# Folded weights and a turned matrix behind the second linear layer, and all residual products in front of it

### What is the reference?

```python
# x: (32, 256, 128), adj: (256, 256)
x = layernorm(x + L0(x, adj))   # spectral product, LN, masked attention of 4 heads, GELU MLP
x = layernorm(x + L1(x, adj))   # A_hat @ x @ W1.T, batch norm over all of the batch, ReLU, @ W2.T, batch norm
x = layernorm(x + L2(x, adj))   # masked attention, then the refinement below
x = layernorm(x + L3(x, adj))   # two graph layers, then LSTMs over windows of 1 to 4 nodes

# L1
h = relu(batchnorm(agg @ W1.T + b1));  out = batchnorm(h @ W2.T + b2)
# L2
refined = attn @ (x @ Wv + bv) @ Wo + bo + x
out = refined + gamma * (adj @ refined - refined) * is_parent      # one matrix G, used turned: GT
# L3, first layer
h = relu(adj @ (x @ Wg0 + bg0))                                     # AggBias = (row sums of adj) * bg0
```

### What was edited?

The products that fold the weights, and the transposes of the refinement matrix G, go behind the last chunk of the second linear layer, into banks 3 and 0. ScalarE copies them out ahead of `z` instead of VectorE in the preamble. Only the product for `b1g` stays in the preamble. All four residual products `x` stand in front of the second linear layer: two ahead of the wait for the statistics and two behind it. G is built in the memory of `GT`, and `BvSpread` in that of `bvo`.

```diff
--- before.py
+++ after.py
@@ -187,7 +187,7 @@
 
 
 ORDER_D = {
-    "PE": [("zt", 0), ("zt", 1), ("x", 2), ("zt", 2), ("x", 3), ("yt", 0), ("zt", 3), ("yt", 1), ("qk", 0),
+    "PE": [("zt", 0), ("zt", 1), ("zt", 2), ("yt", 0), ("zt", 3), ("yt", 1), ("qk", 0),
         ("qk", 1), ("yt", 2), ("s", 0), ("qk", 2), ("yt", 3), ("s", 1), ("v", 0), ("qk", 3), ("s", 2), ("p", 0),
         ("v", 1), ("v", 2), ("s", 3), ("p", 1), ("pv", 0), ("v", 3), ("p", 2), ("pv", 1), ("pv", 2), ("p", 3),
         ("g", 0), ("pv", 3), ("g", 1), ("g", 2), ("g", 3), ("a0", 0), ("a0", 1), ("u0", 0), ("a0", 2), ("u0", 1),
@@ -319,6 +319,7 @@
         cs = sb("cs", [P, 1])
         Wvo = sb("Wvo", [P, D])
         bvo = sb("bvo", [P, D])
+        G, BvSpread = GT, bvo
         AggBias = sb("AggBias", [P, N])
         bl = sb("bl", [P, SKIP * GATES])
         eps = sb("eps", [P, 2 * J])
@@ -372,9 +373,7 @@
 
             Yt = [sb(f"Yt{i}", [P, 2, J, D], scope=sp_) for i in range(2)]
             Ah = sb("Ah", [P, J, N], scope=sp_)
-            G = sb("G", [P, J, N], scope=sp_)
             prod = sb("prod", [P, J, N], scope=sp_)
-            BvSpread = sb("BvSpread", [P, P], scope=sp_)
         PTs = [sb(f"PTs{i}", [P, J, HEADS, N], scope=sa) for i in range(2)]
 
         def tiles(name, dt=F32):
@@ -429,6 +428,7 @@
         Ob, Hb = bank[6], bank[7]
 
         C = bank[4:4 + OWN]
+        Fold, TurnedG = bank[3], bank[0]
         Tot, Turned = Wb
 
 
@@ -437,7 +437,7 @@
         s_adj, s_const, s_eye = sem("s_adj"), sem("s_const"), sem("s_eye")
         s_sq, s_sqe, s_part, s_tot = sem("s_sq"), sem("s_sqe"), sem("s_part"), sem("s_tot")
         s_upper = sem("s_upper")
-        s_deg, s_turned, s_read = sem("s_deg"), sem("s_turned"), sem("s_read")
+        s_deg, s_read = sem("s_deg"), sem("s_read")
 
         s_mats, POWER, NORM, AHAT, REFINE = sem("s_mats"), J, {}, 0, 0
         for n_, k in enumerate(NORMALISED):
@@ -445,9 +445,10 @@
         AHAT, REFINE = NORM[NORMALISED[0]] + 1, NORM[NORMALISED[0]] + 2
         SCALE = NORM[NORMALISED[-1]] + 1
 
-        TURN_AH, TURN_G = NORMALISED[0] + 2, NORMALISED[1] + 2
-        SQUARED = [[(J + 1) * k + m + 1 + (k >= TURN_AH) + (k >= TURN_G) for m in range(J + 1)]
-                   for k in range(SQUARINGS)]
+        TURN_AH = NORMALISED[0] + 2
+        SQUARED = [[(J + 1) * k + m + 1 + (k >= TURN_AH) for m in range(J + 1)] for k in range(SQUARINGS)]
+
+        FOLD_B1, FOLD_REST, FOLD_G = 1, 2, 3
         s_wc, s_xt = sem("s_wc"), [sem(f"s_xt{i}") for i in range(len(XT_GROUPS) - 1)]
         pre = sems("pre", ["wc", "y", "u", "yt", "U", "wm", "fold"])
         xin_in = [sem(f"xin_in{i}") for i in range(RING)]
@@ -865,6 +866,12 @@
 
             for a_, z_ in PIECES:
                 aff(a_, z_)
+            a.wait_ge(pre["fold"], FOLD_REST)
+            a.activation(Wvo[:], Fold[:, 0:P], ACT.Copy)
+            a.activation(bvo[:], Fold[:, P:2 * P], ACT.Copy)
+            a.activation(AggBias[:], Fold[:, N:2 * N], ACT.Copy, scale=col["L3_gnn_bg0"][:, 0:1])
+            a.wait_ge(pre["fold"], FOLD_G)
+            a.activation(GT[:], TurnedG[:].rearrange("p (j n) -> p j n", j=J), ACT.Copy)
             a.wait_ge(bnorm, SC_O)
 
             def z(b):
@@ -930,21 +937,25 @@
         def _(pt):
             pt.wait_ge(s_eye, 8)
 
-            def turn_matrix(bk, m):
+            def turn_matrix(bk, m, done):
                 for c in range(J):
                     for j in range(J):
                         mm = pt.transpose(bk[:, c * N + j * P:c * N + (j + 1) * P], m[:, j, c * P:(c + 1) * P], ident[:])
-                mm.then_inc(s_sq, 1)
+                mm.then_inc(done, 1)
+
+            def folded_bias():
+
+                for c in range(HC):
+                    mm = pt.matmul(Pb[1][:, N + c:N + c + 1], W1[:, c * P:(c + 1) * P], col["L0_gnn_b2"][:],
+                                   start=True, stop=True)
+                mm.then_inc(pre["fold"], 1)
 
             def folded_weights():
 
-                pt.matmul(Pb[1][:, 0:P], w["L2_gnn_WvT"][:], w["L2_gnn_Wo"][:], start=True, stop=True)
-                pt.matmul(Pb[1][:, P:2 * P], BvSpread[:], w["L2_gnn_Wo"][:], start=True, stop=True)
-                for c in range(HC):
-                    pt.matmul(Pb[1][:, N + c:N + c + 1], W1[:, c * P:(c + 1) * P], col["L0_gnn_b2"][:],
-                              start=True, stop=True)
+                pt.matmul(Fold[:, 0:P], w["L2_gnn_WvT"][:], w["L2_gnn_Wo"][:], start=True, stop=True)
+                pt.matmul(Fold[:, P:2 * P], BvSpread[:], w["L2_gnn_Wo"][:], start=True, stop=True)
                 for c in range(J):
-                    mm = pt.matmul(Pb[0][:, 0:N], ones[:], A_T[:, c, :], start=(c == 0), stop=(c == J - 1))
+                    mm = pt.matmul(Fold[:, N:2 * N], ones[:], A_T[:, c, :], start=(c == 0), stop=(c == J - 1))
                 mm.then_inc(pre["fold"], 1)
 
             def times_wc(k, between=None, late=False):
@@ -992,11 +1003,7 @@
                 src = Pw[k % 2]
                 if k == TURN_AH:
                     pt.wait_ge(s_mats, AHAT)
-                    turn_matrix(Turned, Ah)
-                if k == TURN_G:
-                    pt.wait_ge(s_mats, REFINE)
-                    pt.wait_ge(s_turned, 1)
-                    turn_matrix(Turned, G)
+                    turn_matrix(Turned, Ah, s_sq)
                 if k:
                     pt.wait_ge(s_sqe, k)
                 bk = (Sb, Pb)[k % 2]
@@ -1020,7 +1027,7 @@
                 multiply(*pre_turn(k), between=lower, late=k in NORMALISED)
 
             pt.wait_ge(s_sqe, SQUARINGS)
-            folded_weights()
+            folded_bias()
             total(REDUCTIONS - 1, Tot[:, 0:2], part[:, REDUCTIONS - 1, :])
 
             def product(bk, lhs, rhs, n_=P):
@@ -1217,18 +1224,16 @@
 
 
             pt.wait_ge(act["l1"], B)
-            x(0)
+            for b in range(OWN // 2):
+                x(b)
             pt.wait_ge(bnorm, MV_H)
-            x(1)
+            for b in range(OWN // 2, OWN):
+                x(b)
             for c in range(NCH):
                 mm2(c, c % 2)
-
-
-            def later_x(b):
-
-                if b == OWN - 1:
-                    pt.wait_ge(bnorm, MV_O)
-                x(b)
+            folded_weights()
+            pt.wait_ge(B_["ev"], NCH - 1)
+            turn_matrix(TurnedG, G, pre["fold"])
 
             def zt(b):
                 pt.wait_ge(ac["z"], b + 1)
@@ -1341,7 +1346,7 @@
                     mm = pt.transpose(bank[4 * s + 1][:, q * P:(q + 1) * P], windows(s, SKIP, q), ident[:])
                 mm.then_inc(e_[s]["t"], 1)
 
-            own_batches("PE", {"x": later_x, "zt": zt, "yt": yt, "qk": qk2, "v": v2, "s": s2, "p": p2, "pv": pv, "g": gg,
+            own_batches("PE", {"zt": zt, "yt": yt, "qk": qk2, "v": v2, "s": s2, "p": p2, "pv": pv, "g": gg,
                                "u0": u0, "a0": a0, "u1": u1_, "a1": a1})
             by_clock(NU, [(0, gates)])
 
@@ -1426,19 +1431,14 @@
             def scaled_transpose():
                 d.wait_ge(s_sq, SQUARED[TURN_AH][0] - 1)
                 for j in range(J):
-                    e = d.tensor_scalar(AhT[:, j, :], Turned[:, j * N:(j + 1) * N],
-                                        deg[:, 4 * J + j:4 * J + j + 1], None, ALU.mult)
-                    chain(e) if j < J - 1 else e.then_inc(s_turned, 1)
-
-            def transposed_refinement():
-                d.wait_ge(s_sq, SQUARED[TURN_G][0] - 1)
-                chain(d.tensor_copy(GT[:], Turned[:].rearrange("p (j n) -> p j n", j=J)))
+                    chain(d.tensor_scalar(AhT[:, j, :], Turned[:, j * N:(j + 1) * N],
+                                          deg[:, 4 * J + j:4 * J + j + 1], None, ALU.mult))
 
 
             degrees()
             masks()
             chain.sync()
-            others = [(normalised_adjacency, refinement), (scaled_transpose,), (transposed_refinement,)]
+            others = [(normalised_adjacency, refinement), (scaled_transpose,), ()]
             for n_, k in enumerate(NORMALISED):
                 r = n_ + 1
                 d.wait_ge(s_sqe, k)
@@ -1468,11 +1468,8 @@
 
             def folded():
 
-                d.wait_ge(pre["fold"], 1)
-                chain(d.tensor_copy(Wvo[:], Pb[1][:, 0:P]))
-                chain(d.tensor_copy(bvo[:], Pb[1][:, P:2 * P]))
+                d.wait_ge(pre["fold"], FOLD_B1)
                 chain(d.tensor_tensor(b1g[:], col["L0_gnn_b1"][:], Pb[1][:, N:N + HC], ALU.subtract))
-                chain(d.tensor_scalar(AggBias[:], Pb[0][:, 0:N], col["L3_gnn_bg0"][:, 0:1], None, ALU.mult))
 
             def stats(k, u, done):
                 for j in range(J):
```

### Where does the old version spend its time?

One profiled execution on the slowest core, in us unless ns is written; L12 is line 12 of the kernel. 1 busy time (PEld: TensorE's weight loads), 2 busy tenths in 40 slices (PEclk: granted clock), 3 DMA queues, 4 the chain that ended last, 5 costly groups with the idle time before them and its releaser, 6 DMA issues.

```text
span 577.2 us, 13313 instructions; the slowest of 8 cores (572.0 to 577.2 us)
## 1 busy us (share of the span) xinstructions
PE 535.6 (93%) x3987; PEld 433.5 (75%) x3987; DVE 403.4 (70%) x1688; ACT 418.6 (73%) x1184; POOL 259.5 (45%) x520
## 2 busy tenths in 40 slices
PE   4999999889999999999999999999997797999996
PEld 4899987668778768878878778777775544896895
DVE  5422566669879979979978988987868444474466
ACT  2544497788798798888888889789772792437674
POOL 1321463346765665665665554764576000420112
PEclk9999999999999999999999999999999798799999
DMA  8940000011011011011011010010000000001001
GB/s 256 332 143 1 1 3 2 1 37 39 2 39 38 2 38 39 2 37 39 2 39 38 1 39 1 2 38 2 2 1 1 1 1 0 2 27 47 1 1 38
DMA packets 14359, 19.23 MB, mean 33 GB/s; under 512 B 976, under 2 KB 10832, under 8 KB 13648
## 3 DMA queue, kind: packets, MB, share of 16 engines
q1 hardware_dynamic: 14288, 18.38, 10.4%
HBM read 17.33 MB, written 1.05 MB: 32 GB/s over the span
## 4 chain that ended last, share of the span: by engine, by line
PE 64%; ACT 11%; DVE 10%; issue 9%; POOL 5%; POOLq 0%; DVEq 0%; ACTq 0%
PE bank L1207 5%; PE bank L975 5%; PE bank L1086 5%; ACT Ex L787 5%; PE bank L1319 5%; PE bank L1077 4%; PE bank L1007 4%; PE bank L1041 4%; PE bank L1134 4%; PE bank L1028 3%; PE bank L1145 3%; PE bank L1180 3%; PE bank L1104 2%; PE bank L960 2%; PE bank L1033 2%
## 5 line engine op out<-in xcount | busy, mean ns | idle before, releaser
L787 ACT ACTIVATE Ex<-bank,nmax 128x256 f32<-128x256 f32 x256 | 119.2, 487 | 25.3 <-DVE nmax L1530 25.3
L1530 DVE CUSTOM_DVE_ANT_0 bank<-bank,MaskBias 128x256 f32<-128x256 f32 x256 | 100.6, 455 | 24.8 <-PE bank L1077 24.4
L618 POOL TENSOR_TENSOR rs<-ve,nhalf 128x2 f32<-128x2 f32 x104 | 73.5, 707 | 8.2
L1086 PE MATMUL bank<-ident,Ex 128*128 128x128 f32 x512 | 70.2, 274 | 2.7 <-ACT Ex L787 2.7
L800 ACT ACTIVATE PTs<-bank 128x512 f32<-128x512 f32 x128 | 70.8, 649 | 0.9 <-PE bank L1086 0.8
L1086 PEld LDWEIGHTS bank<-ident,Ex 128*128 128x128 f32 x512 | 58.9, 141 | 10.3 <-ACT Ex L787 6.0
L617 POOL TENSOR_TENSOR ve<-mv,eps 128x2 f32<-128x2 f32 x104 | 20.8, 200 | 92.2 <-DVE mv L1482 92.2
L787 ACT ACTIVATION_READ_ACCUMULATOR Ex<-bank,nmax 128x1 f32 x256 | 56.2, 219 | 0.0
L1479 DVE BATCH_NORM_STATS2 bn<-bank 128x6 f32<-128x128 f32 x144 | 35.4, 287 | 18.6 <-PE bank L1116 6.3
L605 POOL TENSOR_TENSOR Hall<-first,Yt 128x512 f32<-128x512 f32 x16 | 20.6, 1286 | 48.0 <-ACT Yt L734 48.0
L628 POOL TENSOR_TENSOR rs<-ve,nhalf 128x2 f32<-128x2 f32 x32 | 22.9, 715 | 36.7 <-DVE ve L1504 36.7
(11 more groups left out here) (253 smaller groups left out, 1349.1 us busy)
## 6 DMA issues: line engine op xcount, KB each, us to landing
Tring<-in_xT SPq DMA_DIRECT2D x16, 256.0 KB, 3.0
Xring<-in_x SPq DMA_DIRECT2D x16, 256.0 KB, 3.5
Hall<-in_xT SPq DMA_DIRECT2D x1, 2048.0 KB, 19.1
weights<-in_weights SPq DMA_DIRECT2D x1, 1152.0 KB, 11.5
Hall<-in_xT SPq DMA_DIRECT2D x1, 1024.0 KB, 13.4
Wih<-in_L_gnn_WihT SPq DMA_DIRECT2D x1, 1024.0 KB, 20.8
Whh<-in_L_gnn_WhhT SPq DMA_DIRECT2D x1, 1024.0 KB, 23.2
Hall<-in_xT SPq DMA_DIRECT2D x1, 768.0 KB, 8.5
```

The source lines that it names most:

```text
L618: return g.tensor_tensor(out_, tmp, nhalf[:, 0:n_], ALU.pow)
L787: e = a.activation(Ex[h][:, j, :], Hd[h][:, j * N:(j + 1) * N], ACT.Exp, scale=-1.0, bias=nmax[:, h, j:j + 1], accum_out=rsum[par][:, j, h ...
L1086: mm = pt.transpose(Hd[h][:, k * N + j * P:k * N + (j + 1) * P], Ex[h][:, j, k * P:(k + 1) * P], ident[:])
L1530: e = d.tensor_tensor_reduce(o, o, MaskBias[:, j, :], -1.0, LARGEST, ALU.add, ALU.min, nmax[:, h, j:j + 1])
```

### How fast was the old version?

| | us |
|---|---|
| median of 3 runs (lowest, highest) | 580.96 (580.46, 587.1) |
| profiled execution, its time | 579.28 |
| profiled execution, span of the slowest core | 577.2 |
| spans of the cores | 572.0 to 577.2 |
| busy: TensorE, VectorE, ScalarE, GpSimd | 535.6, 403.4, 418.6, 259.5 |

### Faster or slower?

Run time went down by 1.0%.

Eight runs of each kernel gave a median of 575.97 us for the changed kernel and 580.88 us for the kernel before. The medians differ by 4.9 us, or 0.8%, and the ratio of the two kernels is 0.9897, with a 95% interval of 0.9854 to 0.9939: the changed kernel is faster. Two of its executions (584.46 and 585.31 us) and three of the kernel before (586.72, 587.1 and 588.85 us) were clearly slower than the others, and without them the medians are 575.8 and 580.5 us; in the same way one execution of 639.42 us is left out of the median of the kernel with only folding and turning moved, further down. The profiled execution took 575.81 us, with a span of 573.7 us on its slowest core (before: 579.28 and 577.2).

A forecast was written before the change was run, and what follows sets the result against it. TensorE was taken to limit the preamble, and a VectorE and GpSimd chain the two normalisations around the second linear layer. 0.6 + 0.5 + 1.4 + 1.0 - 0.5 = 3.0 us: 578.0 from 580.96 us, range 573.5 to 581.5.

The forecast's parts named there:

- The preamble gains 0.6 us: End of the preamble: the last total, at 57.72 us, can start 0.6 us earlier, when VectorE has its operand ready.
- A held clock gains 0.5 us in the layer: Start of the second linear layer: residual products in the wait may hold the clock; up to 1.5 us, counted as 0.5.
- Taking the two late residual products off the path, with the clock held for a while, makes the first normalised batch 1.4 us earlier: Behind the second linear layer: two products of about 0.85 us leave; first normalised batch, at 493.08 us, some 1.4 us earlier.
- A further 1.0 us from a full clock behind it: Behind the first normalised batch: a full clock saves a further 1.0 us, an estimate.
- ScalarE's four copies delay `z` by 0.5 us: Before the activations of 487.92 us: four ScalarE copies (2.07 us), the last behind the transposes; 0.5 us delay, subtracted in full.
- The way to the other side: Second linear layer and following attention: clock falls, moved products at half speed, copies 2 us late, low clock lasts; 583 us.

### Why was the prediction right, and where a step was not?

The forecast was 578.0 us with a range of 573.5 to 581.5 us. The kernel took 575.97 us (580.88 before), so the direction and the range were right, while the gain was 4.9 us and not 3.0.

**The main cause of the measured gain is TensorE's clock in two stretches that follow a wait.** Before, TensorE had little or nothing to do while the batch norm's scale and shift were computed, once ahead of the second linear layer (busy for 2.02 of the 5.00 us from 450 to 455 us) and once for 3.1 us behind it. The granted clock fell to 0.50 (1.2 GHz) on most cores: in the first wait or within 2 us behind it on six of eight, and behind the layer on seven. On the slowest core it was low for some 10 us of the 14 from 486 to 500 us. The change puts useful products into both waits, and the clock is 1.00 (2.4 GHz) on all cores when the work resumes. The proof is a kernel in which nothing was moved and only products nobody reads were added to both waits: 575.48 us against 580.66 us, with the clock at 1.00 on all cores. The relief of the preamble comes on top: with two idle products added behind the layer, the changed kernel kept its clock there on all cores too and took 574.37 us, 1.1 us less than the kernel with nothing moved. The Trainium skill, page "TensorE: Matmul & The Clock Gate", section "What's actually happening", says that the throttled state is the default and that activity releases it. These traces agree, with 0.50 behind a nearly idle wait and 1.00 behind a filled one on the slowest core.

Step by step, as the forecast had them:

- *The preamble gains 0.6 us, because the last sum in it (the total) starts as soon as its operand is there.* The total started 0.41 us earlier on the slowest core, behind an operand that itself came 0.13 us later. One core's layer starts up to 2 us sooner or later than another's, and on the slowest core it starts at 454.9 us in both traces. Over cores it shows: the layer starts at 454.38 us on average in the three profiled kernels with folding and turning behind the layer, and at 454.95 us in the three with them in the preamble. That is 0.6 us, over 24 cores each. The step holds, but not as a part of what the slowest core gained in the two profiled executions.
- *A held clock gains 0.5 us in the layer.* This was the term mis-sized most. On the slowest core the layer went from 30.1 to 28.5 us, the whole 1.6 us that the slow start had cost. With the residual products alone moved, the layer took 28.5 to 28.6 us on every core. The forecast counted a third of what a held clock gives (0.5 of 1.5 us), and the clock held on all eight cores.
- *Taking the two late residual products off the path, with the clock held for a while, makes the first normalised batch 1.4 us earlier.* It came 1.8 us earlier, counted from the first activation behind the batch norm (3.41 us behind it and not 5.16). But the products were the wrong cause. With folding and turning behind the layer and the residual products at their old places, the stretch behind the layer (from the first `zt` to the first product of the attention weights with V) took 14.2 to 14.3 us, as in the changed kernel's best cores. A core of the kernel before that kept its clock there also took 14.3 us with the products on its path. They cost time only at the low clock. At the full clock they fit between the `z` activations and helped to hold it: with two idle products put in their places, the changed kernel took 574.37 us against 580.72 us before.
- *A further 1.0 us from a full clock behind it.* With the step above that made 2.4 us; the slowest core gained 1.8 us there (17.7 to 15.9 us). That the amount came out near is luck, for the 1.4 us were put down to the products, and nearly all of it is clock.
- *ScalarE's four copies delay `z` by 0.5 us.* They did not. The first activation (`z`) started 0.04 us after its shift was ready. From the layer's last product to the first product behind the batch norm (`zt`) it is 3.6 us on every core, with the copies and without them.

On the slowest cores of the two profiled executions the terms come to 1.6 + 1.8 = 3.4 us of the 3.5 us between the spans (577.2 and 573.7). The rest of the 4.9 us lies between executions. The profiled execution of the kernel before was a quick one (579.28 us, the median 580.88): in 14 others its slowest core took 577.9 to 579.4 us. No trace shows where those spent the difference. The time is the maximum over eight cores, and the forecast reasoned on one. The change makes the cores more alike, with 572.0 to 577.2 us before and 571.5 to 573.7 us after, which lowers the maximum by more than the mean of the cores.

The way to the other side (the clock falls all the same, moved products at half speed, copies 2 us late, 583 us) did not come about, since the clock was still 1.00 when the layer ended and the products began at once.

### What carries over to other kernels?

- Where TensorE waits for a short chain on other engines and then runs a long stretch, read the granted clock behind the wait. Work moved into the wait gains twice: where it came from, and by the clock of what follows. Adding products nobody reads is a cheap test of how much of that is the clock.
- A small product on the path between such stretches may be what keeps the clock up, so look at the granted clock again after taking it away.
- On several cores, compare the cores of one execution before you size a clock effect. The ones that kept their clock longest show what is to be had, once other differences between the cores are taken off, and the slowest one sets the time.

### What did the runs show of the hardware that I had not expected?

- The parts did not add up: moving the residual products alone gained 3.1 us and moving the folding alone 4.5 us, but both together 4.9 us (medians of different jobs). Two further idle products brought 6.4 us. The traces show why. With the folding moved, moving the residual products as well shortened the layer (28.9 to 30.5 us, then 28.5 to 28.6), but it emptied the stretch behind, where the clock then fell on five cores (14.2 to 14.3 us, then 14.3 to 15.9). It fell there in none of the three kernels that had products between the `zt` products and a filled gap. Why it fell on five cores and not on the other three is open.
- Small additions suffice. One product more in each half of the wait before the layer, 0.43 us of work each on the slowest core (TensorE busy for 2.89 of 5.00 us in the changed kernel, 2.02 before), changed the layer's start from 0.50 to 1.00 there. The last part of that wait, until `aff` has run, was idle in both.
- The same instructions on the eight cores of one execution meet different clocks: before, the layer took 28.5 us on the quickest core and 30.1 us on the slowest.
